# Expert stage: gate-weighted rows written once per choice, gathered into two buffers one slot ahead, with a bf16 slot table

### What is the reference?

```python
def _L1_ffn_ref(x, ln_gamma, ln_beta, router_w, gate_up_w, down_w):
    xn = _layernorm(x, ln_gamma, ln_beta)
    xf = xn.reshape(-1, D)
    logits = jnp.clip(xf @ router_w.T, -CLAMP, CLAMP)
    m = jnp.max(logits, axis=-1, keepdims=True)
    e = jnp.exp(logits - m)
    probs = e / (jnp.sum(e, axis=-1, keepdims=True) + ROUTER_EPS)
    probs = jnp.clip(probs, ROUTER_EPS, 1.0)
    topk_p, topk_i = jax.lax.top_k(probs, TOP_K)
    dense_gate = jnp.zeros((N, N_EXPERTS), probs.dtype).at[jnp.arange(N)[:, None], topk_i].add(topk_p)
    out = jnp.zeros_like(xf)
    for eid in range(N_EXPERTS):
        xe = xf * dense_gate[:, eid:eid + 1]
        gu = xe @ gate_up_w[eid].T
        gate, up = jnp.split(gu, 2, axis=-1)
        hidden = jax.nn.silu(gate) * up
        out = out + hidden @ down_w[eid].T
    return x + out.reshape(B, S, D)
x = _layernorm(x + _L1_ffn_ref(x, ...), axis=-1)
```

### What was edited?

- The gate multiply leaves the slot loop. ScalarE multiplies all 16 tiles by the first gates (into `scratch`), then by the second gates (in place), and 16 DMAs store the 4096 rows in DRAM as `gated_rows`, one row for each choice. The store of `xn_rows` is gone.
- The gather takes rows by choice from `gated_rows`, straight into one of two buffers that TensorE transposes from. The gather of slot 0 is issued at the end of the first block.
- The slot table has two bf16 values per choice (tile and place) instead of three fp32r ones; VectorE makes all of them (GpSimd made two thirds before), for both choices in one matrix, and the second choice's one-hot matrix has its own space, so it no longer waits for the first choice's matmuls.
- The running sum over 8 experts takes 3 shifted adds instead of 8 steps, and the list of experts by slot is made after the one-hot matrices instead of before.

```diff
             @block.sync
-                for g in range(GROUPS_OF_TILES):
-                    sp.wait_ge(xn_ready, g + 1)
-                    sp.dma_start(xn_rows.rearrange("(n p) d -> p n d", p=P)[:, tiles, :], xn[:, tiles, :]).then_inc(xn_written, 16)
+                for i in range(2):
+                    for g in range(GROUPS_OF_TILES):
+                        sp.wait_ge(gated_ready, i * GROUPS_OF_TILES + g + 1)
+                        sp.dma_start(gated_rows[i * N:(i + 1) * N, :].rearrange("(n p) d -> p n d", p=P)[:, tiles, :],
+                                     gated[i][:, tiles, :]).then_inc(gated_written, 16)
...
             @block.gpsimd
-                pool.wait_ge(in_tile_ready, 1)
-                for i in range(2):
-                    for part, value in enumerate((choice_iota[:, i], gate_parts[:, 0, i])):
-                        nc.gpsimd.tensor_tensor(tile_values[:, i, :, part, :], in_tile[:, i], of_tiles(value), ALU.mult).then_inc(values_ready, 1)
+                pool.wait_ge(gated_written, 16 * 2 * GROUPS_OF_TILES)
+                pool.wait_ge(sources_ready, 1)
+                fetch(pool, 0, 0)
...
             @block.tensor
+                pe.wait_ge(choice_values_ready, 1)
                 for i in range(2):
                     pe.wait_ge(places_ready, i + 1)
-                    pe.wait_ge(values_ready, 2 * (i + 1))
-                    pe.wait_ge(low_values_ready, 1)
-                    for t in range(TILES):
-                        last = nc.tensor.matmul(ps_slots, at_place[:, t, :], tile_values[:, i, t, :, :], ...)
-                    last.then_inc(slots_ready, 1)
+                    for n in range(i * TILES, (i + 1) * TILES):
+                        last = nc.tensor.matmul(ps_choice, at_place[:, n, :], choice_values[:, n, :, :], start=(n == 0), stop=(n == 2 * TILES - 1))
+                last.then_inc(slots_ready, 1)
...
             @block.scalar
+                for i in range(2):
+                    act.wait_ge(gates_ready, i + 1)
+                    for t in range(TILES):
+                        last = nc.scalar.activation(gated[i][:, t, :], xn[:, t, :], ACT.Copy, scale=gates[:, i, t:t + 1])
+                        if t % GROUP == GROUP - 1:
+                            last.then_inc(gated_ready, 1)
...
             @block.vector
+                one_hot(in_tile[:], tile_f[:].rearrange("p i t -> p (i t)"), slot_iota, SLOT_COLUMNS).then_inc(in_tile_ready, 1)
+                nc.vector.tensor_tensor(choice_values[:, :, 0, :], in_tile[:], of_tiles(tile_iota[:]), ALU.mult)
+                nc.vector.tensor_scalar(choice_values[:, :, 1, :], in_tile[:], place[:, 0:1], None, ALU.mult).then_inc(choice_values_ready, 1)
+                for i in range(2):
+                    one_hot(at_place[:, i * TILES:(i + 1) * TILES, :], place_f[:, i, :], place_iota, P).then_inc(places_ready, 1)
...
             the slot loop, GpSimd
-                def step(g, t, u1, u2, u3):
-                    if t is not None:
-                        pool.wait_ge(gathered, 16 * (t + 1))
-                        need(pool, rows_tr_ready, t)
-                        nc.gpsimd.tensor_tensor(row, tokens_in, column(slot_gate, t).to_broadcast([P, D]), ALU.mult).then_inc(row_ready, 1)
-                    if g is not None:
-                        need(pool, row_ready, g)
-                        nc.gpsimd.tensor_copy(tile_token[:], column(token, g)).then_inc(token_ready, 1)
-                        pool.wait_ge(token_ready, g + 1)
-                        nc.gpsimd.indirect_dma_start(tokens_in, None, xn_rows, ...).then_inc(gathered, 16)
+                def step(g, t, u1, u2, u3, turn):
+                    if g is not None and not at(g, 0):
+                        need(pool, rows_tr_ready, g - 1)
+                        pool.wait_ge(gathered, 16 * g)
+                        fetch(pool, g, turn)
...
+        def fetch(pool, g, turn):
+            nc.gpsimd.tensor_copy(tile_source[:], column(source, g)).then_inc(source_ready, 1)
+            pool.wait_ge(source_ready, g + 1)
+            nc.gpsimd.indirect_dma_start(rows_in[turn % 2], None, gated_rows,
+                                         bass.IndirectOffsetOnAxis(ap=tile_source[:], axis=0)).then_inc(gathered, 16)
...
             the slot loop, TensorE
-                        pe.wait_ge(row_ready, t + 1)
+                        pe.wait_ge(gathered, 16 * (t + 1))
-                            last = nc.tensor.transpose(core.ps_q[:, k * P:(k + 1) * P], row[:, k * P:(k + 1) * P], core.ident[:])
+                            last = nc.tensor.transpose(core.ps_q[:, k * P:(k + 1) * P], rows_in[turn % 2][:, k * P:(k + 1) * P], core.ident[:])
```

More of the change, by code:

```diff
@@ L2104, in stage_experts @@
     BATCHED = BANK // D
+    LEFT = EXPERTS // 2
+    CHOICE_PARTS = 2
     GROUPS_OF_TILES = TILES // GROUP
@@ L2113, in stage_experts @@
         order = core.sb(ctx, "ex_order", [P, EXPERTS])
-        picks = [core.sb(ctx, f"ex_pick{i}", [P, TILES, EXPERTS]) for i in range(2)]
+        picks = core.sb(ctx, "ex_picks", [P, 2, TILES, EXPERTS])
         work = core.sb(ctx, "ex_work", [P, TILES, EXPERTS])
@@ L2120, in stage_experts @@
         ones = core.sb(ctx, "ex_ones", [P, P], BF16)
-        count = core.sb(ctx, "ex_count", [P, EXPERTS])
         count_int = core.sb(ctx, "ex_count_int", [P, EXPERTS], I32)
         ends = core.sb(ctx, "ex_ends", [P, EXPERTS])
+        reach = [core.sb(ctx, f"ex_reach{i}", [P, LEFT + EXPERTS]) for i in range(3)]
         starts = core.sb(ctx, "ex_starts", [P, EXPERTS])
@@ L2131, in stage_experts @@
         place = core.sb(ctx, "ex_place", [P, 1])
[L2132 to L2136, removed]
+        tile_iota = core.sb(ctx, "ex_tile_iota", [P, 2 * TILES])
+        unused, choice_f = (core.sb(ctx, f"ex_{n}", [P, SLOT_COLUMNS]) for n in ("unused", "choice_f"))
+        choice, source = (core.sb(ctx, f"ex_{n}", [P, SLOT_COLUMNS], I32) for n in ("choice", "source"))
+        tile_choice, tile_source = (core.sb(ctx, f"ex_tile_{n}", [P, 1], I32) for n in ("choice", "source"))
         front_ctx = ExitStack()
-        tile_values = core.sb(front_ctx, "ex_tile_values", [P, 2, TILES, 3, SLOT_COLUMNS], F32R)
-        at_place = core.sb(front_ctx, "ex_at_place", [P, TILES, P], F32R)
+        choice_values = core.sb(front_ctx, "ex_choice_values", [P, 2 * TILES, CHOICE_PARTS, SLOT_COLUMNS], BF16)
+        at_place = core.sb(front_ctx, "ex_at_place", [P, 2 * TILES, P], BF16)
         gamma_row, beta_row = (core.sb(front_ctx, f"ex_{n}_row", [P, D]) for n in ("gamma", "beta"))
         past = core.sb(front_ctx, "ex_past", [P, SLOT_COLUMNS, EXPERTS])
-        in_tile = core.sb(front_ctx, "ex_in_tile", [P, 2, TILES, SLOT_COLUMNS])
+        in_tile = core.sb(front_ctx, "ex_in_tile", [P, 2 * TILES, SLOT_COLUMNS], BF16)
         xn_tr = [core.sb(front_ctx, f"ex_xn_tr{i}", [P, BATCHED, KD, P]) for i in range(2)]
@@ L2146, in stage_experts @@
         act_gate, hidden = (flat[:, D + i * FF:D + (i + 1) * FF] for i in range(2))
-        row, tokens_in, rows_out = (flat[:, i * D + 3 * FF:(i + 1) * D + 3 * FF] for i in (1, 2, 3))
+        rows_in, rows_out = [flat[:, i * D + 3 * FF:(i + 1) * D + 3 * FF] for i in (1, 2)], flat[:, 3 * D + 3 * FF:4 * D + 3 * FF]
         hidden_tr = flat[:, D + 2 * FF:D + 3 * FF].rearrange("p (k t) -> p k t", k=KF)
-        xn_rows = nc.dram_tensor("xn_rows", (N, D), F32).ap()
+        gated_rows = nc.dram_tensor("gated_rows", (2 * N, D), F32).ap()
         choice_rows = nc.dram_tensor("choice_rows", (2 * N + P, D), F32).ap()
@@ L2156, in stage_experts @@
         loaded, masks_step, masks_ready, scaled_ready = sem("loaded"), sem("masks_step"), sem("masks_ready"), sem("scaled_ready")
-        xn_written, in_tile_ready, places_ready = sem("xn_written"), sem("in_tile_ready"), sem("places_ready")
-        low_values_ready = sem("low_values_ready")
-        values_ready, slots_ready = sem("values_ready"), sem("slots_ready")
+        in_tile_ready, places_ready = sem("in_tile_ready"), sem("places_ready")
+        choice_values_ready, slots_ready, sources_ready = sem("choice_values_ready"), sem("slots_ready"), sem("sources_ready")
+        gates_ready, gated_ready, gated_written = sem("gates_ready"), sem("gated_ready"), sem("gated_written")
         dve_step, rstd_ready, xn_ready = sem("dve_step"), sem("rstd_ready"), sem("xn_ready")
@@ L2163, in stage_experts @@
         ranks_ready, gathered = sem("ranks_ready"), sem("gathered")
-        row_ready, token_ready, choice_ready = sem("row_ready"), sem("token_ready"), sem("choice_ready")
+        source_ready, choice_ready = sem("source_ready"), sem("choice_ready")
         rows_tr_ready, rows_hi_ready, rows_lo_ready = sem("rows_tr_ready"), sem("rows_hi_ready"), sem("rows_lo_ready")
@@ L2173, in stage_experts @@
         offset_ready = sem("offset_ready")
-        LOADS, MASKS = 3, 7
+        LOADS, MASKS = 3, 10
         ps_route = core.ps_q[:, 0:ROUTES]
@@ L2178, in stage_experts @@
```

(114 more changed lines are left out.)

1 line of the change is left out of this document (removed).

### What did one profiled run look like?

How to read it: one execution, slowest core, us unless ns; L and a number is a source line. 1 busy time by engine, 2 the same in 40 slices (tenths; PEclk the granted TensorE clock), 3 DMA queues, 4 the chain that set the end, 5 groups by cost and what they waited for, 6 DMA issues and landing times. The chain is left out here.

```text
span 1420.8 us, 25057 instructions
## 1 busy us (share of the span) xinstructions
PE 1197.0 (84%) x8059; PEld 873.5 (61%) x8060; DVE 881.0 (62%) x1545; ACT 743.3 (52%) x2046; POOL 608.3 (43%) x664
## 2 busy tenths in 40 slices
PE   7888589575999999999899999998984368999970
PEld 4544367454667767776666777665763357777750
DVE  2588799773445555563445566665886656677745
ACT  2598457334556556655555566652661035555532
POOL 1155457557436223322633322101664336666635
PEclk9999799797899999999999999999996569999995
DMA  9100000010010010001010001005401001111105
GB/s 303 27 1 0 0 1 2 1 30 16 16 30 16 16 30 16 16 1 31 15 25 17 5 16 45 1 1 224 133 1 45 23 19 49 44 48 48 48 33 178
DMA packets 36136, 56.04 MB, mean 39 GB/s; under 512 B 6528, under 2 KB 27392, under 8 KB 36032
## 3 DMA queue, kind: packets, MB, share of 16 engines
q1 hardware_dynamic: 32288, 44.47, 10.5%
q0 software_dynamic: 3744, 10.23, 2.2%
HBM read 34.90 MB, written 9.31 MB: 31 GB/s over the span
## 5 line engine op out<-in xcount | busy, mean ns | idle before, releaser
L2016 DVE TENSOR_REDUCE ga_neg_top<-ps 128x1 f32<-128x128 f32 (+7 forms) x256 | 181.9, 752 | 195.2 <-PE ps L1786 194.8
L1897 ACT ACTIVATE ga_e<-ps,ga_neg_top 128x128 f32<-128x128 f32 (+7 forms) x256 | 188.2, 743 | 7.5 <-DVE ga_neg_top L2016 6.8
L1906 ACT COPY ga_e_tr<-ps 128x512 f32<-128x512 f32 (+3 forms) x192 | 92.0, 479 | 174.6 <-PE ps L1795 172.1
L1795 PE MATMUL ps<-ident,ga_e 128*128 128x128 f32 x1152 | 165.1, 279 | 0.8 <-DVE ga_e_tr L2024 0.8
L1811 PE MATMUL ps<-ga_e_tr,ga_v 128*64 128x256 f32 x1152 | 151.7, 391 | 4.1 <-ACT ga_att L1914 4.1
L1795 PEld LDWEIGHTS ps<-ident,ga_e 128*128 128x128 f32 x1152 | 123.3, 142 | 28.0 <-ACT ga_e L1897 14.7
L2024 DVE COPY ga_e_tr<-ps 128x128 f32<-128x128 f32 (+3 forms) x192 | 105.8, 551 | 35.1 <-PE ps L1795 34.8
L2528 DVE TENSOR_TENSOR ex_w_lo<-ex_gate_up,ex_w_hi 128x1024 fp32r<-128x1024 f32 x78 | 92.7, 1229 | 42.1 <-ACT ex_w_hi L2493 42.0
L1971 POOL TENSOR_TENSOR ga_q_lo<-shared,ga_q_hi 128x1024 fp32r<-128x1024 f32 x15 | 35.5, 2370 | 175.5 <-ACT ga_q_hi L1887 175.5
L2493 ACT CAST ex_w_hi<-ex_gate_up 128x1024 fp32r x78 | 77.9, 1046 | 50.5 <-PEq L2189 35.0
L1811 PEld LDWEIGHTS ps<-ga_e_tr,ga_v 128*64 128x64 f32 x1152 | 72.4, 136 | 48.9 <-issue 23.3
(11 more groups left out here) (330 smaller groups left out, 2738.7 us busy)
## 6 DMA issues: line engine op xcount, KB each, us to landing
shared<-shared SPq DMA_DIRECT2D x80, 128.0 KB, 2.4
ex_gate_up<-in_ex_gate_up SPq DMA_DIRECT2D x1, 8192.0 KB, 24.3
ex_down<-in_ex_down SPq DMA_DIRECT2D x1, 4096.0 KB, 35.7
x_tr<-in_x_tr SPq DMA_DIRECT2D x4, 512.0 KB, 7.3
x_nat<-in_x SPq DMA_DIRECT2D x1, 2048.0 KB, 11.7
xn_rows<-x_tr SPq DMA_DIRECT2D x8, 256.0 KB, 2.1
x_tr<-choice_rows SPq DMA_DIRECT2D x8, 256.0 KB, 4.9
shared<-choice_rows SPq DMA_DIRECT2D x8, 256.0 KB, 5.5
```

Of the source, the lines that this page charges most:

```text
L1795: last = nc.tensor.transpose(ps_tr[n % 2][:, (kb - k0) * P:(kb - k0 + 1) * P], e[half][t % 2][:, kb * P:(kb + 1) * P], core.ident[:])
L1897: nc.scalar.activation(e[half][t % 2][:, 0:blocks(t) * P], ps_scores(t, half), ACT.Exp, bias=neg_top[t % 2][:, half:half + 1], accum_out=s ...
L1906: nc.scalar.copy(e_tr[g % 2][:, k0:k1, half, t % 2 * P:(t % 2 + 1) * P], ps_tr[n % 2][:, 0:(k1 - k0) * P].rearrange("p (k t) -> p k t", t= ...
L2016: nc.vector.tensor_reduce(neg_top[t % 2][:, half:half + 1], ps_scores(t, half), AX.X, ALU.max, negate=True).then_inc(top_ready, 1)
```

### How fast was the old version?

| quantity | value |
|---|---|
| median time | 1422.87 us |
| the profiled execution's own time | 1422.48 us |
| its span | 1420.8 us |
| last step of the first block (`ex_token`) starts | 1144.95 us |
| first weight matmul of slot 0 starts | 1152.42 us |
| GpSimd's gate multiply of two slots in succession starts | 1289.60 us and 1295.08 us |
| GpSimd's four-slot turn of the loop, the same multiply at 1195.09 us and 1217.35 us | 22.26 us |
| PE busy, whole kernel | 1197.0 us (84%) |
| POOL busy, whole kernel | 608.3 us (43%) |
| median time to landing of a store to `xn_rows` (256 KB) | 2.1 us |

### Faster or slower?

Run time went down by 1.6%.

The changed kernel takes 1398.80 us (median of four runs, 1398.04 to 1399.93) against 1422.03 us before in the same comparison: 0.9837 of the time before, 95% interval 0.9820 to 0.9854. It is 23.2 us faster.

What follows compares the result with a forecast made beforehand. The prediction took VectorE's chain to bound the first block and GpSimd, which never waits, the loop. Front 11 us, loop about 4 us and pipeline fill 1 us sum to 16 us, giving 1407 us, range 1400 to 1413 us.

Steps and rivals of the forecast that it cites:

- Step 1: End of the first block: VectorE's chain sets the end; the indices are ready near 1133.5 us, 11.6 us earlier.
- Step 2: First block, beside VectorE's chain: 32 ScalarE multiplies take 12 us; stores land by about 1129 us, before the indices.
- Step 3: Front: the gather holds the block's end about 2 us, its latency runs under the weight casts; 11 us gained.
- Step 4: Slot loop: without GpSimd's multiply TensorE limits at about 5.4 us against 5.56 us a slot; about 4 us gained.
- Step 5: Start of the slot loop: 1 us gained while the pipeline fills.
- The feared way to be slower: Loop: gather waits for TensorE ahead of the scatter, pushing TensorE 0.7 us in each of 39 slots, 1439 us; slower 0.03.

### Why was the prediction wrong, and where it was right?

**The cause.** The kernel is 23.2 us faster for two main reasons. The end of the expert front, from the arrival of the ranks (the counts from which VectorE works out each choice's place in the slots) to the first gathered rows, is shorter: with the new front alone (the old one-buffer loop with a GpSimd multiply behind it) the kernel took 1409.6 us, 11.7 us less than the 1421.3 us before it in the same comparison. And GpSimd no longer limits the slot loop: with one multiply of the same size put back on unused data the four-slot turn went from 21.43 to 22.29 us (22.26 us before) and the kernel from 1398.8 to 1406.4 us, so taking it out is worth 7.6 us, where the prediction had 4 us. The second row buffer gives the rest, between 1.5 us (counted from the arrival of the ranks) and 3.2 us (1409.6 against 1406.4 us in the medians, with single times that overlap).

**Step 1, VectorE's chain sets the end of the front, and the indices come 11.6 us earlier: right.** From the ranks to the last index it took 27.0 us before and takes 14.3 us after, 12.7 us less. The estimate was 1.1 us short, mostly because the two products were priced alike at 1.4 us; the trace shows 1.49 us for the product of two tensors and 0.55 us for the one with a value per partition, at the same 1280 elements. The Trainium skill, VectorE: DVE Perf Modes, The perf-mode tier table, puts `tensor_scalar` on bf16 in SBUF in a faster tier than `tensor_tensor`. The two rows agree in the order; the second tensor of the product is fp32 here, so how far apart the tiers lie on bf16 alone is not shown.

**Step 2, ScalarE's multiplies and the stores stay off the path: right.** The 32 multiplies took 6.49 and 6.47 us, 13.0 us in all where 12 us were priced, and ended at 1125.5 us, 6 us before the indices.

**Step 3, the front is worth 11 us, read at the first weight matmul: right at that mark by luck, and the wrong mark for a loop that GpSimd limits.** That matmul is 11.1 us earlier, 10.6 us counted from the ranks. But two misses cancel in this: the indices came 12.7 us earlier and not 11.6 us, and the gather that was moved into the first block delayed the matmul by 2.1 us, where the prediction took off 0.6 us. Its latency did not run under the weight casts. They started at 1137.40 us, when TensorE had already begun to transpose the gathered rows (1136.73 us), and with the gather put back behind the block, in the old one-buffer loop on the new front, they started 4.0 us earlier after the ranks. And the loop before was as long as GpSimd's chain from its first multiply, 221.7 us with the old front and 221.7 us with the new, whether or not the first gather was issued ahead of the block. Counted to that multiply, with the late first gather, the front is 12.7 us shorter (31.9 against 19.2 us from the ranks). The early first gather made TensorE start later and left the end where it was: 1409.58 us with it and 1409.61 us without, in the one-buffer loop. In the changed kernel, which GpSimd no longer limits, the first gather behind the block was not tried; whether the 2.1 us can be had there is open.

**Step 4, without the multiply TensorE becomes the limit at about 5.4 us a slot, 4 us in all: the mechanism right in the main, the size wrong. This is the step that failed.** It was worth 8.0 us, counted from the ranks. The prediction read 0.10 us of free time from the modelled end of the down matmuls. In the changed kernel the next transposes start before such an end, 1.73 us after a down group that is shown as 1.89 us long, and three slots of four take 5.2 us. TensorE's floor is therefore some 0.2 us lower than was read; the mean slot is 5.36 us, not 5.4 to 5.45 us, against 5.57 us with the multiply. Over 38 slots that is 8 us, which the run with the spare multiply confirms. The kernel before showed the lower floor once the GpSimd chain had held TensorE up: there TensorE's transposes at 1184.98 and 1190.18 us are 5.20 us apart, with no wait of its matmuls between. The Trainium skill, Perfetto Trace Analysis, Identifying the Most-Contended Engine, calls matmul busy time a poor measure of how close a kernel is to roofline, since matmuls are pipelined. The trace agrees: TensorE was shown busy 161.1 of 166.4 us in the steady loop before, and the same work still went from 5.57 to 5.36 us a slot. Nor is TensorE the only limit after: with two buffers for the scattered rows the turn falls to 21.14 us, since ScalarE's copy waited for the scatter in one slot of four.

**Step 5, 1 us while the pipeline fills: somewhat too small.** The first six slots went from 37.2 to 32.0 us. The single-buffer chain let the first scatter go out only behind five gathers, and TensorE, ahead for three slots, then stood 2.33 us. But this hole is GpSimd's chain made visible, and adding its 5.2 us to the front's 12.7 us would count the early first gather twice; the second buffer itself is worth 1.45 us (from the ranks) to 3.2 us (medians).

**The feared way to be slower did not come.** With the gather ahead of it the scatter is late for ScalarE, but only in one slot of four and by 0.46 us of TensorE's time, not 0.7 us in each. How much of that is the order, and how much the length of the scatter itself (2.05 us in that slot), was not tried.

Counted from the ranks to the last hidden multiply, the sum is: new front 12.65 us, early first gather 0.35 us, second buffer 1.45 us, multiply gone 8.04 us, together 22.5 us; the prediction had 11 us for the first two and 5 us for the others.

### What carries over to other kernels?

In a software pipeline where one engine waits for no other, the loop is as long as that engine's chain from its first instruction (221.6 to 221.7 us in three kernels here), so measure a change of the front there and not at the first matmul. A gather that is moved ahead of a point where all engines meet can delay them all: here ScalarE's first step behind that point came 4.0 us later. Before sizing what TensorE can give back behind another engine, look for the shortest distance between the starts of two equal groups of matmuls, not for gaps between shown ends. An engine that issues indirect DMAs pays for them in its own time: 1.0 us for a gather and 0.8 us between its index copy and the gather here, so element-wise work beside them on that engine is dear even when it looks 43% busy over the whole kernel.

### What did the runs show of the hardware?

- The same scatter instruction, 128 rows of 1 KB, held GpSimd for 1.00 us in some slots and 2.05 us in others of the same loop. What separates them is where they start. In the six traces, the kernel before, the kernel after and the four experiments, all 169 scatters that started while VectorE's subtraction of weights was running took 1.15 to 2.06 us, and all 65 others took 0.98 to 1.04 us, also where a subtraction began during them (1251.08 us against 1251.37 us above). The long one at 1256.58 us started 0.05 us after a pair of subtractions began and ended 0.26 us before they did. So part of the time that GpSimd's chain takes in the loop before, where 34 of 39 scatters were long, is set by VectorE. A run with the subtraction moved was not made.
- In the kernel before, TensorE stood still for 0.74 us and then for 2.33 us, and the granted clock over the next 3.11 us was 0.57. With the old loop on the new front (first gather late) it stood still for 0.94 us and for 2.33 us, and the granted clock of the next 3.11 us was 1.00. The same idle time can cost the clock or not.
